# Row gathers written out one by one, with a semaphore, a sum, a relu and a matmul wait for each

## The chip, the cores and the metric

The kernel runs on one core of one Trainium2 chip. The metric is the device time of one execution in microseconds (us), the median of several runs.

## What is computed

One layer of a graph network, followed by a mixture of experts, on 1250 nodes of 512 features with 20000 edges (float32). The change lies in the edge part of the graph layer:

```python
# xn = layernorm(x);  src, dst: 20000 node numbers, dst is sorted
msg = relu(xn[src] + edge_attr)                       # (20000, 512)
agg = segment_sum(msg, dst, num_segments=1250)        # (1250, 512)
h   = xn + agg
h   = relu(h @ W1 + b1) @ W2 + b2
x1  = x + batchnorm(xn + h)
# then: layernorm, router with 8 experts and top-2, silu(g) * u, down projection
out = x1 + moe(layernorm(x1))
```

## The kernel before

**Staging.** The kernel first normalises the rows of x (xn), writes them to a DRAM tensor (xn_rows), and turns the edge indices so that the indices of a step lie along the partitions (srcT, dstT). Then comes the edge stage, and behind it the two layers of the graph network, the batch norm, the router and the experts with their weights. Each engine has its own program; they meet at semaphores only.

**The edge stage.** Edges are handled in 40 steps of 512 (STEP), four row tiles (J = 4) of 128 edges to a step; the last step has 32 edges in one tile. Buffers of five steps go round in a ring (RING = 5), r being the place in the ring and g the step. For each step

- SP loads 512 rows of edge_attr into ea[r] with one transfer of 1 MB (L255), once the step five back has been through PE (s_step);
- POOL (gathers, L348 to L356) copies the step's indices from srcT to idx[r] (L349), waits for its own copy, and issues four indirect transfers (L354), each of which fetches 128 rows of xn_rows by 128 indices to xg[r, :, j, :]. All four raise one semaphore, s_xg[r]. Ahead of the copy it waits for the sum of the step five back (s_sum; L365 and L369), which has read the buffer;
- DVE (add, L674) waits for ea[r] and for all four gathers, and adds them in one instruction of 128x2048 (L678);
- ACT (relu, L443) applies the relu in place, in one instruction of 128x2048 (L445);
- PE (segment, L1079) multiplies each tile by a one-hot matrix of its dst numbers and so sums the rows of one node. A step is multiplied once for every tile of 128 nodes that its sorted dst numbers touch (a unit; lo to hi). PE waits for the relu once per unit (s_msg) and for the one-hot tile per matmul (s_hot). DVE writes the one-hot tiles (L702) and adds the product of the unit before to agg (L693).

The order on DVE is written out by hand: the one-hot tiles and products of step g, then the sum of step g + 2 (`segment(g)`, then `add(g + 2)`). The engines' loops run over seven rounds of the ring and write out the last round; POOL also writes out the first.

**Behind the stage.** SP issues the loads of W1 and W2 behind the last edge rows. DVE finishes agg, PE turns it (L1035) and the first layer begins.

Of the kernel before, what the change touches and what calls it, by code (L numbers as in the profile page):

```python
# [8 lines left out]
I32 = mybir.dt.int32  # L9
ALU = mybir.AluOpType  # L10
ACT = mybir.ActivationFunctionType
AX = mybir.AxisListType

P = 128
# [5 lines left out]
def gnn_moe_program(nc, x, src, dst, edge_attr, W1, b1, W2, b2, gamma, beta,  # L20
# [9 lines left out]
    NX, _, H = w_gate.shape  # L30
# [4 lines left out]
    J = 4  # L35
    STEP = P * J
    NFULL = E // STEP
    TAILP = E - NFULL * STEP
    NSTEP = NFULL + 1
    RING = 5  # L40
    ROUNDS = NSTEP // RING
# [23 lines left out]
    xn_dram = nc.dram_tensor("xn_rows", [N, D], F32, kind="Internal").ap()  # L65
# [4 lines left out]
    with ExitStack() as ctx:  # L70
        def sb(name, shape, dt=F32):
            return ctx.enter_context(nc.sbuf_tensor(name, shape, dt))

        def sem(name):
            return ctx.enter_context(nc.semaphore(name))
# [7 lines left out]
        def at(name, offset, shape, dt=F32):  # L83
            return nc.alloc_sbuf_tensor_at(name, [P, *shape], dt, offset=base + offset)
# [15 lines left out]
        ea = at("ea", O_G, [RING, J, D])  # L100
        xg = at("xg", O_G + 40 * KB, [RING, J, D])
# [35 lines left out]
        stats = sb("stats", [P, NT, 6])  # L137
        dstT = sb("dstT", [P, NSTEP, J])
        srcT = sb("srcT", [P, NSTEP, J], I32)
        idx = sb("idx", [P, RING, J], I32)  # L140
        span = sb("span", [NSTEP, 2])
        span_i = sb("span_i", [1, 2, NSTEP], I32)
        span_f = sb("span_f", [1, 2, NSTEP])
# [47 lines left out]
        def sems(names):  # L191
            return [sem(n) for n in names.split()]
# [6 lines left out]
        s_vec, s_w12h, s_w12l, s_dve = sems("s_vec s_w12h s_w12l s_dve")  # L199
        s_w12 = [sem(f"s_w{i}") for i in (1, 2)]  # L200
        s_ea = [sem(f"s_ea{r}") for r in range(RING)]
        s_xg = [sem(f"s_xg{r}") for r in range(RING)]
        s_idxc, s_idxr, s_sum, s_msg, s_step = sems("s_idxc s_idxr s_sum s_msg s_step")
        s_hot, s_seg, s_acc, s_agg = sems("s_hot s_seg s_acc s_agg")
        s_tr, s_trh, s_trl = sems("s_tr s_trh s_trl")
        s_l1, s_u, s_uh, s_ul, s_l2, s_l2c = sems("s_l1 s_u s_uh s_ul s_l2 s_l2c")
# [22 lines left out]
        def flag(engine, row, n):  # L229

            n = bass.ds(n, 1) if not isinstance(n, int) else slice(n, n + 1)
            return engine.value_load(tile_v[0:1, row, n], min_val=0, max_val=1)
# [96 lines left out]
        @block.gpsimd  # L329
        def _(pool):  # L330
            pool.memset(ident[:, :], 0.0).then_inc(s_zero, 1)
            pool.memset(before[:, :], 1.0).then_inc(s_zero, 1)
            pool.memset(ones[:, :], 1.0).then_inc(s_zero, 1)
            pool.memset(y_sb[:, :], 0.0).then_inc(s_zero, 1)
            pool.memset(slot_i[:, :], 0).then_inc(s_zero, 1)
            pool.wait_ge(s_zero, 3)
            pool.affine_select(out=ident[:, :], in_=ident[:, :], compare_op=ALU.not_equal, fill=1.0, base=0,
                               pattern=[[-1, P]], channel_multiplier=1).then_inc(s_const, 1)

            pool.affine_select(out=before[:, :], in_=before[:, :], compare_op=ALU.is_gt, fill=0.0, base=0,  # L340
                               pattern=[[1, P]], channel_multiplier=-1).then_inc(s_const, 1)
            pool.iota(node_i[:, :], pattern=[[1, NP]], base=0, channel_multiplier=0).then_inc(s_const, 1)
            pool.iota(tok_i[:, :], pattern=[[P, NT]], base=0, channel_multiplier=1).then_inc(s_const, 1)
            pool.iota(em8_i[:, :], pattern=[[1, NX]], base=-NX, channel_multiplier=0).then_inc(s_const, 1)

            def gathers(g, count, r, parts=P, width=J):  # L348
                pool.tensor_copy(idx[:, r, :], srcT[:, bass.ds(g, 1), :].rearrange("p a j -> p (a j)")  # L349
                                 ).then_inc(s_idxc, 1)  # L350
                pool.wait_ge(s_idxc, count)
                pool.sem_inc(s_idxr, 1)
                for j in range(width):
                    pool.indirect_dma_start(xg[0:parts, r, j, :], None, xn_dram[:, :],  # L354
                                            bass.IndirectOffsetOnAxis(ap=idx[0:parts, r, j:j + 1], axis=0)
                                            ).then_inc(s_xg[r], 16)  # L356

            pool.wait_ge(s_idx, 1)
            pool.wait_ge(s_xnd, 16 * len(GROUPS))
            for r in range(RING):  # L360
                gathers(r, r + 1, r)
            with pool.Fori(1, ROUNDS - 1) as i:
                for r in range(RING):
                    g = i * RING + r
                    pool.wait_ge(s_sum, g - RING + 1)  # L365
                    gathers(g, g + 1, r)
            for r in range(RING):
                g = NSTEP - RING + r
                pool.wait_ge(s_sum, g - RING + 1)  # L369
                if g < NFULL:  # L370
                    gathers(g, g + 1, r)
                else:
                    gathers(g, g + 1, r, TAILP, 1)


            pool.wait_ge(s_sloti, 1)
            pool.wait_ge(s_x2d, 32)
            def rows_of(n):
                pool.indirect_dma_start(rows[:, n % RROWS, :], None, x2_dram[:, :],  # L379
                                        bass.IndirectOffsetOnAxis(ap=slot_i[:, n:n + 1], axis=0)  # L380
                                        ).then_inc(s_rows, 16)
                pool.wait_ge(s_rows, 16 * (n + 1))
                pool.sem_inc(s_rrdy, 1)

            def add_results(n):

                pool.wait_ge(s_ysb, n + 2)
                pool.wait_ge(s_added, 16 * (n + 1))
                pool.indirect_dma_start(sum_dram[:, :], bass.IndirectOffsetOnAxis(ap=target[:, n:n + 1], axis=0),  # L389
                                        y_sb[:, :], None, compute_op=ALU.add).then_inc(s_added, 16)  # L390

            for n in range(RROWS):
                rows_of(n)
            pool.dma_start(sum_dram[NP:NP + P, :], y_sb[:, :]).then_inc(s_added, 16)
            pool.wait_ge(s_sum0, 32)
            pool.wait_ge(s_target, 1)
            for n in range(SLOTS):
                if n < SURE:
                    add_results(n)
                else:  # L400
                    with pool.If(flag(pool, 2, n)):
                        add_results(n)
                if n + RROWS <= SLOTS:
                    pool.wait_ge(s_rcur, n + 1)
                    rows_of(n + RROWS)
            last = pool.value_load(last_i[0:1, 0:1], min_val=SURE - 1, max_val=SLOTS - 1)
            pool.wait_ge(s_added, last * 16 + 32)
            pool.sem_inc(s_all, 1)
# [3 lines left out]
        def _(act):  # L412
# [28 lines left out]
                    act.copy(xnT[:, c, :, :], ps[:, 2 + c % 2, :].rearrange("p (k n) -> p k n", k=KD)  # L441
                             ).then_inc(s_xntc, 1)
            def relu(r, count, width=J):  # L443
                act.wait_ge(s_sum, count)
                act.activation(ea[:, r, 0:width, :], ea[:, r, 0:width, :], ACT.Relu).then_inc(s_msg, 1)  # L445

            with act.Fori(0, ROUNDS - 1) as i:
                for r in range(RING):
# [1 line left out]
            for r in range(RING):  # L450
                g = NSTEP - RING + r
# [15 lines left out]
            for n, (lo, w) in enumerate(CHUNKS):  # L467
                for m in range(KD):
                    i = n * KD + m
# [31 lines left out]
            for half in (0, 1):  # L501
                a, b = half * HALF, (half + 1) * HALF
# [82 lines left out]
        def _(dve):  # L585
# [88 lines left out]
            def add(r, count, width=J):  # L674

                dve.wait_ge(s_ea[r], count * 16)
                dve.wait_ge(s_xg[r], count * 16 * J - 16 * (J - width))
                dve.tensor_tensor(ea[:, r, 0:width, :], ea[:, r, 0:width, :], xg[:, r, 0:width, :], ALU.add  # L678
                                  ).then_inc(s_sum, 1)

            unit = dve.alloc_register("unit")
            behind = dve.alloc_register("behind")
# [41 lines left out]
            for r in range(RING):  # L724
                g = NSTEP - RING + r
# [82 lines left out]
            for half in (0, 1):  # L808
                a, b = half * HALF, (half + 1) * HALF
# [222 lines left out]
        def _(pe):  # L1032
# [46 lines left out]
            def segment(g, r, count, width=J):  # L1079
                lo, hi = (pe.value_load(span_v[0:1, k, bass.ds(g, 1)], min_val=0, max_val=NT - 1) for k in (0, 1))  # L1080
                with pe.Fori(lo, hi + 1) as k:
                    u = pe.snap(unit, min_val=1, max_val=NSTEP * NT)
                    pe.wait_ge(s_msg, count)
                    pe.wait_ge(s_acc, u)
                    acc = ps[:, bass.ds(u % 2, 1), :].rearrange("p a d -> p (a d)")
                    parts = P if width == J else TAILP
                    for j in range(width):
                        pe.wait_ge(s_hot, u * J - (J - 1) + j)
                        pe.matmul(acc, onehot[0:parts, j, :], ea[0:parts, r, j, :], start=(j == 0),  # L1089
                                  stop=(j == width - 1)).then_inc(s_seg, J // width)  # L1090
                    pe.reg_add(unit, unit, 1)

                pe.matmul(ps[:, 2, 0:1], ident[:, :], ident[:, 0:1], start=True, stop=True).then_inc(s_step, 1)
# [5 lines left out]
            for r in range(RING):  # L1099
                g = NSTEP - RING + r  # L1100
# [198 lines left out]
```

## Time and profile before

| | |
|---|---|
| runs | 896.22, 902.43, 903.16 us |
| median | 902.43 us |
| profiled execution, span | 901.0 us |
| mean granted TensorE clock | 0.927 |
| edge stage on POOL, first to last gather's start | 26.53 to 311.73 us |
| edge rows and gathers, each | 41 MB |

The span is the time from the first to the last instruction of one profiled execution; the profile holds no other time of that execution. Busy time counts an instruction from start to end, waits inside it included; "idle before" is the time in which the engine stood still ahead of an instruction, put down to what ended it. "issue" is a wait for which the profile shows no releaser.

### The profile page before, as it was taken

The page shows a single profiled execution, that of the slowest core. Times are in us where ns is not written, and L with a number is a line of the kernel's source. Part 1 is how long each engine was busy: PE and PEld are TensorE (multiplying, and loading weights), DVE is VectorE, ACT ScalarE, POOL GpSimd, SP SyncE. Part 2 cuts the span into 40 slices and gives each one's busy share as a digit, 9 for nine tenths or more (in the row PEclk, how much of TensorE's full clock was granted, in tenths as well). Part 3 has the DMA queues.
Part 4 walks back from the last instruction along what each step waited for, and adds up shares of the span by engine and source line. Part 5 has one row for each costly group of instructions (what it writes and reads, how often), then busy time and mean ns, then how long its engine had stood idle before and what let it go on. Part 6 is the DMA issues. An engine that isn't in the chain of part 4 may idle for free.

```text
span 901.0 us, 12144 instructions
## 1 busy us (share of the span) xinstructions
PE 757.6 (84%) x3154; PEld 547.1 (61%) x3155; DVE 470.1 (52%) x753; ACT 278.6 (31%) x290; POOL 305.7 (34%) x264
## 2 busy tenths in 40 slices
PE   1466657767797779999599999999999999999992
PEld 0223323333343348878378788888888888888882
DVE  7445455555565654475772646353454635345420
ACT  2413222132222235244133334253233524323310
POOL 1677777777677600000022122211212221131110
PEclk9778978898898999997599999999999999999997
DMA  8777888788888701116254737343463624445004
GB/s 306 274 254 274 310 302 281 249 308 297 275 284 274 280 1 47 42 52 224 74 195 132 228 116 223 90 155 114 140 210 117 209 77 156 140 128 174 12 12 137
DMA packets 48538, 161.59 MB, mean 179 GB/s; under 512 B 5950, under 2 KB 5966, under 8 KB 43480
## 3 DMA queue, kind: packets, MB, share of 16 engines
q1 hardware_dynamic: 26048, 98.52, 29.8%
q0 software_dynamic: 18288, 54.87, 21.3%
q10 hardware_dynamic: 4184, 7.99, 2.5%
q8 instruction: 8, 0.13, 0.1%
q14 instruction: 10, 0.08, 0.0%
HBM read 146.99 MB, written 16.92 MB: 182 GB/s over the span
## 4 chain that ended last, share of the span: by engine, by line
PE 47%; POOL 20%; issue 17%; DMA 8%; DVE 4%; DVEq 1%; POOLq 1%; ACT 1%
POOL xg L354 17%; PE ps L1041 13%; PE ps L1045 13%; PE ps L1043 13%; DMA rows<-x_rows,slot_i 4%; PE ps L1035 4%; POOL idx L349 3%; DMA sum_rows<-y_sb,target 2%; PE ps L1089 1%; PE ps L1184 1%; PE ps L1154 1%; DVE stats L613 1%; DMA xg<-xn_rows,idx 1%; DMA xn_rows<-xn 1%; DMA x_sb<-in_x_dram 1%
## 5 line engine op out<-in xcount | busy, mean ns | idle before, releaser
L1089 PE MATMUL ps<-ea,onehot 128*128 128x512 f32 (+1 forms) x386 | 206.3, 688 | 87.9 <-DVE onehot L702 87.7
L354 POOL DMA_INDIRECT xg<-xn_rows,idx x157 | 191.9, 1222 | 69.8 <-issue 38.4
L1089 PEld LDWEIGHTS ps<-ea,onehot 128*128 128x128 f32 (+1 forms) x386 | 81.4, 220 | 181.8 <-issue 170.3
L389 POOL DMA_INDIRECT sum_rows<-y_sb,target x24 | 52.4, 2184 | 318.2 <-DVE y_sb L940 318.2
L678 DVE TENSOR_TENSOR ea<-ea,xg 128x2048 f32<-128x2048 f32 (+1 forms) x40 | 90.0, 2251 | 106.2 <-DMA xg<-xn_rows,idx 106.2
L445 ACT ACTIVATE ea<-ea 128x2048 f32<-128x2048 f32 (+1 forms) x40 | 75.2, 1879 | 215.6 <-DVE ea L678 215.6
L1041 PE MATMUL ps<-gu_h,rT_h 128*128 128x512 f32 x384 | 106.0, 398 | 1.9 <-DVE rT_l L920 1.5
L1043 PE MATMUL ps<-gu_l,rT_h 128*128 128x512 f32 x384 | 103.3, 391 | 0.0
L1045 PE MATMUL ps<-gu_h,rT_l 128*128 128x512 f32 x384 | 102.8, 389 | 0.0
L927 DVE TENSOR_TENSOR hid<-hid,ps 128x512 f32<-128x512 f32 x48 | 30.8, 682 | 121.7 <-ACT hid L532 121.7
L379 POOL DMA_INDIRECT rows<-x_rows,slot_i x28 | 32.2, 1149 | 168.3 <-DVE slot_i L898 133.7
L829 DVE TENSOR_TENSOR gu_l<-raw,gu_h 128x2048 fp32r<-128x2048 f32 x32 | 73.1, 2291 | 27.2 <-ACT gu_h L482 24.1
L1043 PEld LDWEIGHTS ps<-gu_l,rT_h 128*128 128x128 f32 x384 | 72.6, 189 | 15.6
L1045 PEld LDWEIGHTS ps<-gu_h,rT_l 128*128 128x128 f32 x384 | 72.1, 188 | 15.0
L1041 PEld LDWEIGHTS ps<-gu_h,rT_h 128*128 128x128 f32 x384 | 70.8, 189 | 16.2 <-DVE rT_l L920 1.7
L532 ACT ACTIVATE hid<-ps 128x512 f32<-128x512 f32 x48 | 26.1, 596 | 168.8 <-PE ps L1045 168.8
L1041 PE MATMUL ps<-dn_h,hidT_h 128*128 128x512 f32 x192 | 77.3, 403 | 0.0
L1045 PE MATMUL ps<-dn_h,hidT_l 128*128 128x512 f32 x192 | 75.2, 392 | 0.0
L1043 PE MATMUL ps<-dn_l,hidT_h 128*128 128x512 f32 x192 | 74.8, 390 | 0.0
L482 ACT CAST gu_h<-raw 128x2048 fp32r<-128x2048 f32 x32 | 61.0, 1913 | 39.3 <-PE ps L1045 26.0
L702 DVE TENSOR_TENSOR onehot<-node,dstT 128x128 f32 (+1 forms) x193 | 46.9, 287 | 24.3 <-PE ps L1089 24.0
L940 DVE TENSOR_SCALAR y_sb<-ps,w_slot 128x512 f32<-128x512 f32 x24 | 18.0, 750 | 70.7 <-PE ps L1045 62.1
(194 smaller groups left out, 867.4 us busy)
## 6 DMA issues: line engine op xcount, KB each, us to landing
ea<-in_edge_attr_dram SPq DMA_DIRECT2D x39, 1024.0 KB, 6.7
raw<-in_L_ffn_w_gate_dram SPq DMA_DIRECT2D x32, 512.0 KB, 3.9
raw<-in_L_ffn_w_up_dram SPq DMA_DIRECT2D x32, 512.0 KB, 4.8
raw<-in_L_ffn_w_down_dram SPq DMA_DIRECT2D x32, 512.0 KB, 4.7
x_rows<-xn ACTq DMA_DIRECT2D x2, 1280.0 KB, 7.1
sum_rows<-x_sb ACTq DMA_DIRECT2D x2, 1280.0 KB, 6.6
xg<-xn_rows,idx POOLq DMA_INDIRECT x157, 5.4
out_dram<-sum_rows SPq DMA_DIRECT2D x1, 2496.0 KB, 9.2
```

The source lines that it names most:

```text
L354: pool.indirect_dma_start(xg[0:parts, r, j, :], None, xn_dram[:, :], bass.IndirectOffsetOnAxis(ap=idx[0:parts, r, j:j + 1], axis=0)).then_ ...
L389: pool.indirect_dma_start(sum_dram[:, :], bass.IndirectOffsetOnAxis(ap=target[:, n:n + 1], axis=0), y_sb[:, :], None, compute_op=ALU.add). ...
L445: act.activation(ea[:, r, 0:width, :], ea[:, r, 0:width, :], ACT.Relu).then_inc(s_msg, 1)
L482: act.copy(gu_h[k][:, :], raw[:, k % SRING, :]).then_inc(s_guh, 1)
L678: dve.tensor_tensor(ea[:, r, 0:width, :], ea[:, r, 0:width, :], xg[:, r, 0:width, :], ALU.add).then_inc(s_sum, 1)
L702: dve.tensor_tensor(onehot[:, j, :], node[:, bass.ds(k * P, P)], dstT[:, bass.ds(g, 1), j].broadcast_to([P, P]), ALU.is_equal).then_inc(s_ ...
L829: dve.tensor_tensor(gu_l[k][:, :], raw[:, k % SRING, :], gu_h[k][:, :].bitcast(F32), ALU.subtract).then_inc(s_gul, 1)
L1035: return pe.transpose(ps[0:cols, bank, c0:c0 + parts], source, ident[0:parts, 0:parts])
L1041: pe.matmul(o, lh, rh, start=first, stop=False, skip_group_check=True)
L1043: pe.matmul(o, lh, rl, start=False, stop=False, skip_group_check=True)
L1045: ins = pe.matmul(o, ll, rh, start=False, stop=last, skip_group_check=True)
L1089: pe.matmul(acc, onehot[0:parts, j, :], ea[0:parts, r, j, :], start=(j == 0), stop=(j == width - 1)).then_inc(s_seg, J // width)
```

## The change

POOL's loop is written out in Python: 157 gathers with fixed step and place. The indices are read from srcT itself, so the copy into idx, the tensor idx and the two semaphores behind the copy go. Each gather of 128 rows has its own semaphore s_xg[r][j], and its own wait for the sum of the tile that used its buffer before. The sum, the relu and PE's wait for the relu are made once for each tile j in place of once for four; s_sum and s_msg now count tiles, four to a step (the last step's single tile raises them by four).

```diff
-        idx = sb("idx", [P, RING, J], I32)
-        s_xg = [sem(f"s_xg{r}") for r in range(RING)]
-        s_idxc, s_idxr, s_sum, s_msg, s_step = sems("s_idxc s_idxr s_sum s_msg s_step")
+        s_xg = [[sem(f"s_xg{r}_{j}") for j in range(J)] for r in range(RING)]
+        s_sum, s_msg, s_step = sems("s_sum s_msg s_step")
...
-            def gathers(g, count, r, parts=P, width=J):
-                pool.tensor_copy(idx[:, r, :], srcT[:, bass.ds(g, 1), :].rearrange("p a j -> p (a j)")
-                                 ).then_inc(s_idxc, 1)
-                pool.wait_ge(s_idxc, count)
-                pool.sem_inc(s_idxr, 1)
+            def gathers(g, parts=P, width=J):
                 for j in range(width):
-                    pool.indirect_dma_start(xg[0:parts, r, j, :], None, xn_dram[:, :],
-                                            bass.IndirectOffsetOnAxis(ap=idx[0:parts, r, j:j + 1], axis=0)
-                                            ).then_inc(s_xg[r], 16)
+                    if g >= RING:
+                        pool.wait_ge(s_sum, (g - RING) * J + j + 1)
+                    pool.indirect_dma_start(xg[0:parts, g % RING, j, :], None, xn_dram[:, :],
+                                            bass.IndirectOffsetOnAxis(ap=srcT[0:parts, g, j:j + 1], axis=0)
+                                            ).then_inc(s_xg[g % RING][j], 16)
...
-            for r in range(RING):
-                gathers(r, r + 1, r)
-            with pool.Fori(1, ROUNDS - 1) as i:
-                for r in range(RING):
-                    g = i * RING + r
-                    pool.wait_ge(s_sum, g - RING + 1)
-                    gathers(g, g + 1, r)
-            for r in range(RING):
-                g = NSTEP - RING + r
-                pool.wait_ge(s_sum, g - RING + 1)
+            for g in range(NSTEP):
                 if g < NFULL:
-                    gathers(g, g + 1, r)
+                    gathers(g)
                 else:
-                    gathers(g, g + 1, r, TAILP, 1)
+                    gathers(g, TAILP, 1)
...
             def relu(r, count, width=J):
-                act.wait_ge(s_sum, count)
-                act.activation(ea[:, r, 0:width, :], ea[:, r, 0:width, :], ACT.Relu).then_inc(s_msg, 1)
+                for j in range(width):
+                    act.wait_ge(s_sum, count * J - (J - 1) + j)
+                    act.activation(ea[:, r, j, :], ea[:, r, j, :], ACT.Relu).then_inc(s_msg, J // width)
...
                 dve.wait_ge(s_ea[r], count * 16)
-                dve.wait_ge(s_xg[r], count * 16 * J - 16 * (J - width))
-                dve.tensor_tensor(ea[:, r, 0:width, :], ea[:, r, 0:width, :], xg[:, r, 0:width, :], ALU.add
-                                  ).then_inc(s_sum, 1)
+                for j in range(width):
+                    dve.wait_ge(s_xg[r][j], count * 16)
+                    dve.tensor_tensor(ea[:, r, j, :], ea[:, r, j, :], xg[:, r, j, :], ALU.add
+                                      ).then_inc(s_sum, J // width)
...
-                    pe.wait_ge(s_msg, count)
                     pe.wait_ge(s_acc, u)
                     acc = ps[:, bass.ds(u % 2, 1), :].rearrange("p a d -> p (a d)")
                     parts = P if width == J else TAILP
                     for j in range(width):
                         pe.wait_ge(s_hot, u * J - (J - 1) + j)
+                        pe.wait_ge(s_msg, count * J - (J - 1) + j)
```

## Rows read from the trace of the kernel before

**Rows 1.** The chain that ended last, the whole span: shares by engine and by line.

```profile
PE 47%; POOL 20%; issue 17%; DMA 8%; DVE 4%; DVEq 1%; POOLq 1%; ACT 1%
POOL xg L354 17%; PE ps L1041 13%; PE ps L1045 13%; PE ps L1043 13%; DMA rows<-x_rows,slot_i 4%; PE ps L1035 4%; POOL idx L349 3%; DMA sum_rows<-y_sb,target 2%; PE ps L1089 1%; PE ps L1184 1%; PE ps L1154 1%; DVE stats L613 1%; DMA xg<-xn_rows,idx 1%; DMA xn_rows<-xn 1%; DMA x_sb<-in_x_dram 1%
```

**Rows 2.** Waits, 25 to 318 us: waiter, releaser, total us, times, longest us.

```profile
ACT ea L445 <- DVE ea L678: 211.6, 39, 10.2
...
DVE ea L678 <- DMA xg<-xn_rows,idx: 106.2, 27, 10.5
PE ps L1089 <- DVE onehot L702: 87.3, 27, 11.2
```

**Rows 3.** POOL's groups, 25 to 318 us: busy, mean ns, idle before, releasers.

```profile
L354 POOL DMA_INDIRECT xg<-xn_rows,idx x157 | 191.9, 1222 | 69.8 <-issue 38.4 <-POOL idx L349 31.4
L349 POOL COPY idx<-srcT 128x4 int32 (+1 forms) x40 | 25.5, 638 | 21.7 <-DMA xn_rows<-xn 21.5
```

**Rows 4.** POOL's timeline: the first and the last gather (start, duration).

```profile
26.53 1.29 POOL L354 DMA_INDIRECT xg<-xn_rows,idx  x1 [0.92 <-POOL idx L349]
...
311.73 0.90 POOL L354 DMA_INDIRECT xg<-xn_rows,idx  x1 [0.82 <-POOL idx L349]
```

**Rows 5.** POOL's timeline: one undisturbed step, and the next one's copy.

```profile
237.13 0.19 POOL L349 COPY idx<-srcT 128x4 int32 x1
238.10 0.97 POOL L354 DMA_INDIRECT xg<-xn_rows,idx  x1 [0.79 <-POOL idx L349]
239.38 0.95 POOL L354 DMA_INDIRECT xg<-xn_rows,idx  x1 [0.30 <-issue]
240.63 0.95 POOL L354 DMA_INDIRECT xg<-xn_rows,idx  x1 [0.30 <-issue]
241.88 0.95 POOL L354 DMA_INDIRECT xg<-xn_rows,idx  x1 [0.30 <-issue]
242.84 1.51 POOL L349 COPY idx<-srcT 128x4 int32 x1
```

**Rows 6.** Timeline of all engines: a gather beside a sum on DVE.

```profile
79.85 2.29 DVE L678 TENSOR_TENSOR ea<-ea,xg 128x2048 f32<-128x2048 f32 x1 [6.61 <-DMA xg<-xn_rows,idx]
79.94 3.03 POOL L354 DMA_INDIRECT xg<-xn_rows,idx  x1 [0.30 <-issue]
...
82.16 0.94 DVE L702 TENSOR_TENSOR onehot<-node,dstT 128x128 f32 x4
...
82.98 0.19 POOL L349 COPY idx<-srcT 128x4 int32 x1
```

**Rows 7.** DVE's groups by form, 25 to 318 us: the sums of four tiles.

```profile
L678 DVE TENSOR_TENSOR ea<-ea,xg 128x2048 f32<-128x2048 f32 x39 | 89.3, 2291 | 106.2 <-DMA xg<-xn_rows,idx 106.2
```

**Rows 8.** Timeline: the last step's sum and relu of one tile.

```profile
322.16 0.68 DVE L678 TENSOR_TENSOR ea<-ea,xg 128x512 f32<-128x512 f32 x1
322.88 0.63 ACT L445 ACTIVATE ea<-ea 128x512 f32<-128x512 f32 x1 [3.95 <-DVE ea L678]
```

**Rows 9.** The chain that ended last, 205 to 212 us: start, us, what.

```profile
209.06 0.03 POOLq L365
...
209.20 0.09 POOL xg L354
```

**Rows 10.** The chain that ended last, the end of the stage.

```profile
308.05 6.55 DMA xg<-xn_rows,idx
...
314.69 0.34 DVE ea L678
...
315.07 0.19 DVEq L697
...
316.90 0.07 DVE onehot L702
```

**Rows 11.** DMA queues, 26 to 316 us: packets, MB, share of 16 engines.

```profile
q0 software_dynamic: 12512, 40.97, 43.1%
q1 hardware_dynamic: 6432, 40.96, 38.0%
```

**Rows 12.** Six microseconds of dense transfers: last three columns clock, DMA share, GB/s.

```profile
110.00:116.00 6.00, 1.83 (x6) 0.78 (x5) 0.54 (x1) 0.00 (x0) 4.29 (x6) 0.86 1.01 414
```

## The prediction

> **What bounds the kernel now.** I read the chain that ended last first. POOL has 20% of it, line 354 (the gathers) alone 17%, so the edge stage, where gathers and edge rows are summed and scattered, is set by the engine that issues the gathers [rows 1]. Next come the waits inside that stage. ACT stands 211.6 us for DVE's sum, DVE stands 106.2 us for the gathers to land, PE stands 87.3 us for DVE's one-hot tiles [rows 2]: everybody waits, in a row, and the row begins at the gathers. Third, POOL's own groups: the idle time ahead of its gathers is "issue" and its own index copy, never DVE, so POOL never stood on a sum [rows 3]. POOL is the pace of the stage.
>
> The stage's length on POOL goes from the start of the first gather, 26.53, to that of the last, 311.73: 285.2 us for 156 intervals [rows 4]. It divides into four things.
> - In an undisturbed step a gather takes 0.95 us with 0.30 us behind it, so 1.25 us from start to start; 156 of them are 195.0 us. The index copy takes 0.19 us and the gather behind it starts 0.79 us after it, where 0.30 would be usual: 0.68 us a step, 39 steps, 26.5 us [rows 5].
> - Stalls. The gather at 79.94 takes 3.03 us; a DVE sum started at 79.85, just ahead of it, and ended at 82.14. The gather ends 0.83 us after the sum, that is, it did nearly all its work once the sum was over, although four one-hot tiles followed on DVE at once [rows 6]. All gathers together are busy for 191.9 us, against 157 x 0.949 = 149.0; the 40 copies for 25.5 against 40 x 0.20 = 8.0 [rows 3, 5]. The stalls are 42.9 + 17.5 = 60.4 us, 1.55 us for each of 39 sums.
> - What remains of "issue": 38.4 - 118 x 0.30 = 3.0 us [rows 3], which I put to the loop's control.
>
> 195.0 + 26.5 + 60.4 + 3.0 = 284.9, within 0.3 us of the 285.2 measured.
>
> **The change part by part.**
>
> *Copy, its wait and the loop.* 26.5 + 3.0 us leave POOL's row, and all of that lies on the path, since POOL never waits. What is left has a floor of 195.0 us plus stalls.
>
> *Sums of a quarter.* A full sum is 2.29 us [rows 7]. The only one of one row tile, in the last step, is 0.68 us, and its relu 0.63 [rows 8]; four make 2.72 and 2.52 us. On DVE that is 0.43 x 39 = 17 us more, hidden in the 106.2 us in which it waits for gathers; on ACT it lies in 211.6 us of waiting [rows 2]. If that cover were gone, it would cost the 17 us.
>
> The stall per gather changes with it. A gather started t behind a sum's start is late by (sum - t + 0.83) - 0.95. For 2.29 us and t spread over one interval of 1.25 us the mean is 2.17 - 0.62 = 1.55, just what the rows gave. For 0.68 us only t below 0.56 delays it, so the mean is 0.56 x 0.56 / 2 / 1.25 = 0.125 us a sum: 157 sums, 20 us. Nothing in the trace shows four short sums running back to back, so this has bounds: 0 if sums and gathers never meet, 60 us if four in a row hold POOL as one long sum does. I take 20, because in [rows 6] POOL got in at the border between two DVE instructions that followed each other without a gap. POOL then needs 195 + 20 = 215 us (195 to 255).
>
> The Trainium skill (SBUF — State Buffer, Who interferes with whom) says that a DVE instruction with two SBUF inputs excludes a GpSimd instruction that reads SBUF, for the whole instruction, whichever starts first. The trace agrees for one long sum, 3.03 us against 0.95. Taken alone, the rule would let the total lock time, which grows by 17 us, decide, and it speaks against this change; rival B prices that.
>
> *A wait ahead of each gather.* The wait asks for a sum 20 gathers back. At 209.06 POOL's sequencer passes line 365, the wait for the next step's sum, while the second gather of the present step has yet to start at 209.20: it runs ahead of its engine, so a wait that is already satisfied costs nothing [rows 9]. If it is not satisfied, the 0.79 us behind the copy is the price, 0.49 us more for each gather [rows 5]. I take nothing: a gather lands some 6.55 us after its issue [rows 10], about five gathers later, and the ring allows 20. Behind the waiting instruction only further gathers queue; DVE waits for those.
>
> *A matmul's wait on its own relu.* DVE writes the one-hot tiles of a step behind the sum for the step two later, so the relus they belong to were done a step earlier, and PE's idle time ends with the one-hots [rows 2]. A finer relu wait brings nothing forward: 0, and the added waits lie in PE's 87.3 us. The same holds at the end of the stage. The last full sum starts at 314.69, but behind its first 0.34 us the chain runs through DVE's sequencer (line 697, register loads), and the one-hots come at 316.90, 2.21 us behind the sum's start [rows 10]. A last sum of 0.68 us looks like 1.6 us gained; the sequencer's work is late next, so I count 0 (bounds 0 and 1.6).
>
> *The transfers.* When POOL gets quicker, the DMA engines have the same bytes in less time. Gathers took 43.1% and edge rows 38.0% of 16 engines over 290 us: 235 us of packet time for 40.97 + 40.96 MB [rows 11]. At the best rate of six microseconds, 414 GB/s at a full share [rows 12], 81.93 MB need 198 us. So the DMA needs 198 to 235 us, and I take 235, because packets of both queues were in flight together when that sum was measured, as they will be. The Trainium skill (SBUF — State Buffer, A bandwidth-pool intuition that's wrong) gives about 358 GB/s between HBM and a core; by it the same bytes would be an estimated 229 us; the trace's 414 over six microseconds stands above it, and its 285 us stage below.
>
> *Sum.* The stage is as long as the later of POOL (215) and DMA (235). DVE, without its waits for gathers, would need 285.2 - 106.2 + 17 = 196 us, so it isn't late next [rows 2]. 285.2 - 235 = 50 us off. Everything behind the stage keeps its time. The profile gives a span of 901.0 us, and the median of the runs, 902.43, is 1.4 above it, which I add back: 901.0 - 50 + 1.4 = 852 us.
>
> **The rivals.**
>
> *A, the transfers don't bind:* packets overlap better when they are dense, as in [rows 12], and POOL alone is the limit: 215 us, 70 off, 832 us. For it: POOL has never yet filled the DMA, share 0.81 on average over the stage by [rows 11]. Against it: 414 GB/s has been held for six microseconds only.
>
> *B, the short sums hold POOL as much as the long ones:* 195 + 60 = 255 us, 30 off, 872 us. For it: DVE often has several landed gathers at once behind a one-hot series. Against it: the border in [rows 6].
>
> *C, gathers and sums lock in phase:* each gather starts just behind a sum of 0.68 us that an earlier gather's landing has started; it then takes 0.68 + 0.83 + 0.30 = 1.81 us. 156 of these are 282 us, 3 off: 899 us, no change. Against it: landings are paced by transfers and spread more than a short sum lasts; one landing at 6.55 us is 5.2 intervals, no whole number.
>
> *D, slower: the wait ahead of each gather drains POOL's queue* as the wait behind the copy does, 0.49 us for each: 156 x (1.25 + 0.49) + 20 = 291 us, 6 more than now, and with the 60 us of stalls 331, 46 more: 908 to 948 us, say 910. It decides from the point at which POOL is 20 gathers ahead of the sums; before, it never waited for one [rows 3]. An edit that does nothing at all isn't possible here, since the copies are on the path.
>
> **How the numbers follow.** Forecast 0.50, A 0.18, B 0.20, C 0.07, D 0.05. The time is the forecast's, 852. The range takes in A and B with their widths, 831 to 878 us, and leaves out C and D. One per cent, 9 us, is about what a measurement of this kernel tells from no change. Faster by over 1%: 0.50 + 0.18 + 0.20 = 0.88; within 1%: 0.07; slower: 0.05.
>
> **What would show it.** Right: POOL has no index copy; gathers 1.25 us apart except beside sums; sums of about 0.68 us; no gather longer than about 1.6 us; the stage some 50 us shorter; DMA share near 1 in it; DVE still waiting for gathers. Wrong: gathers of 2 us and more (B), mean interval of 1.8 us with every gather near 1.5 (C), idle time of POOL put down to DVE's sums (D), DMA share well below 1 with POOL gapless (A). The sum fails if DVE or PE turns out late: DVE waiting for edge rows or PE at a lower granted clock would give back part of the 50 us.

## The result and the profile after

The changed kernel takes 826.6 us (median of four runs, 825.6 to 828.88), the kernel before beside it 899.33 us; the ratio is 0.918, 95% interval 0.913 to 0.924. The forecast was 852 us, its range 831 to 878. The direction was right, the size too small by a third: 73 us came off where 50 had been expected.

The profiled execution of the changed kernel has a span of 827.1 us, 73.9 less than that of before. First its chain, shares by engine and by line (the lines are those of the changed kernel: the gathers are L351, the sums L668, the one-hot tiles L692, the stage's matmuls L1079).

```profile
PE 69%; issue 8%; DMA 8%; DVE 7%; POOL 4%; DVEq 2%; ACT 1%; POOLq 0%
PE ps L1031 16%; PE ps L1035 16%; PE ps L1033 16%; PE ps L1079 13%; PE ps L1025 5%; DMA xg<-xn_rows,srcT 4%; POOL xg L351 3%; DMA sum_rows<-y_sb,target 2%; PE ps L1174 1%; DVE ea L668 1%; DVE onehot L692 1%; DVEq L687 1%; DMA rows<-x_rows,slot_i 1%; PE ps L1144 1%; DVE stats L602 1%
```

Against [rows 1], POOL fell from 20% of the chain to 4%, and the stage's matmuls rose from 1% to 13%. Next the waits of the edge stage, 20 to 260 us:

```profile
ACT ea L434 <- DVE ea L668: 123.3, 51, 8.9
...
POOL xg L351 <- issue: 41.8, 137, 0.3
PE ps L1079 <- DVE onehot L692: 36.2, 25, 10.4
...
DVE ea L668 <- DMA xg<-xn_rows,srcT: 17.3, 12, 5.3
...
POOL xg L351 <- DVE ea L668: 5.8, 19, 0.3
```

DVE now waits 17.3 us for gathers, where it waited 106.2 [rows 2]. POOL has 19 waits put down to a sum, none longer than the usual 0.30 us between gathers, so they cost nothing. POOL's group of gathers (busy, mean ns, idle before):

```profile
L351 POOL DMA_INDIRECT xg<-xn_rows,srcT x157 | 158.9, 1012 | 69.0 <-issue 41.8 <-DMA xn_rows<-xn 21.5 <-DVE ea L668 5.8
```

The copies are gone, and the gathers' 191.9 us of [rows 3] are 158.9: with 149.0 for 157 undisturbed ones, 9.9 us of stalls are left of 60.4. POOL's timeline has the first and the last gather, to be held against [rows 4]:

```profile
25.20 1.45 POOL L351 DMA_INDIRECT xg<-xn_rows,srcT  x1 [21.47 <-DMA xn_rows<-xn]
...
230.75 0.88 POOL L351 DMA_INDIRECT xg<-xn_rows,srcT  x1 [0.30 <-issue]
```

156 intervals in 205.6 us, 79.6 less than before. How a gather now stands beside the sums is seen in the timeline of all engines, which merges DVE's four sums into one line:

```profile
73.85 2.49 DVE L668 TENSOR_TENSOR ea<-ea,xg 128x512 f32<-128x512 f32 x4
...
74.49 1.46 POOL L351 DMA_INDIRECT xg<-xn_rows,srcT  x1 [0.30 <-issue]
...
76.26 0.94 DVE L692 TENSOR_TENSOR onehot<-node,dstT 128x128 f32 x4
```

The four sums of 0.69 us begin (2.49 - 0.69) / 3 = 0.60 us apart, so the second runs from 74.45 to 75.14. The gather that starts just inside it ends at 75.95, 0.81 us behind the second sum's end, and not 0.83 us behind the end of the fourth (76.34), as [rows 6] would give for one long sum.

The end of the stage has the last sums of four tiles, last matmuls and last product added (the same execution's timeline):

```profile
243.67 2.49 DVE L668 TENSOR_TENSOR ea<-ea,xg 128x512 f32<-128x512 f32 x4
...
246.57 7.13 PE L1079 MATMUL ps<-ea,onehot 128*128 128x512 f32 x16
...
258.89 0.69 DVE L683 TENSOR_TENSOR agg<-agg,ps  x1 [0.54 <-PE ps L1079]
```

From the last gather's start to the last product 28.1 us pass. Before it was 18.4: there the last product started at 330.12, in a row like this one. So the ledger of the span is 79.6 (POOL's row) + 1.3 (first gather earlier) - 9.7 (a longer end) = 71.2 us at the stage's end, and 2.7 more behind it: 73.9.

Most of the longer end stands on PE. Before, the chain that ended last stayed with POOL's gathers to 308.05 [rows 10]. In the changed kernel the last gather's transfer in it starts at 124.41 and takes 11.37 us to land; from there to the end of the stage the chain runs mostly through the stage's matmuls and holds no gather (start, us, what; two stretches of the chain):

```profile
124.41 11.37 DMA xg<-xn_rows,srcT
...
138.24 9.30 PE ps L1079 x16
...
231.37 3.70 PE ps L1079 x8
...
246.58 7.12 PE ps L1079 x16
```

Of the 28.1 us behind the last gather's start, matmuls hold 19.1. So in the changed kernel POOL's row is on this chain only up to about 125 us, and PE sets the pace of the rest.

The transfers, 24 to 260 us (packets, MB, share of 16 engines), and two stretches of the stage (the last three columns are clock, DMA share, GB/s):

```profile
q0 software_dynamic: 12512, 40.97, 47.1%
q1 hardware_dynamic: 6432, 40.96, 43.5%
```

```profile
190.00:200.00 10.00, 9.69 (x26) 4.59 (x25) 7.74 (x20) 4.26 (x8) 7.76 (x8) 1.00 1.02 406
...
210.00:220.00 10.00, 9.26 (x25) 4.32 (x25) 8.61 (x21) 4.87 (x8) 7.56 (x8) 1.00 1.02 404
```

The rate of [rows 12], 414 GB/s over six microseconds, is not quite reached for long, but nearly: of the 20 windows of ten microseconds from 30 to 230, 14 lie between 396 and 407 GB/s. PE is busy 9.69 and 9.26 us of ten in the two shown, at the full clock (1.00 of 2.4 GHz).

### The profile page after: what moved, and what is told of

Read it like the earlier page. It is cut to its first block, busy times and chain, and to the rows that moved or that the text cites. A ratio compares the mean times of both kernels' runs of the same rounds, so it can differ in the third digit from the quotient of the medians.

```text
span 827.1 us, 12416 instructions
## 1 busy us (share of the span) xinstructions
PE 735.5 (89%) x3154; PEld 538.8 (65%) x3155; DVE 479.5 (58%) x870; ACT 299.2 (36%) x407; POOL 246.6 (30%) x224
## 4 chain that ended last, share of the span: by engine, by line
PE 69%; issue 8%; DMA 8%; DVE 7%; POOL 4%; DVEq 2%; ACT 1%; POOLq 0%
PE ps L1031 16%; PE ps L1035 16%; PE ps L1033 16%; PE ps L1079 13%; PE ps L1025 5%; DMA xg<-xn_rows,srcT 4%; POOL xg L351 3%; DMA sum_rows<-y_sb,target 2%; PE ps L1174 1%; DVE ea L668 1%; DVE onehot L692 1%; DVEq L687 1%; DMA rows<-x_rows,slot_i 1%; PE ps L1144 1%; DVE stats L602 1%
## 5 line engine op out<-in xcount | busy, mean ns | idle before, releaser
L1079 PE MATMUL ps<-ea,onehot 128*128 128x512 f32 (+1 forms) x386 | 185.5, 629 | 36.9 <-DVE onehot L692 36.2
L351 POOL DMA_INDIRECT xg<-xn_rows,srcT x157 | 158.9, 1012 | 69.0 <-issue 41.8
L1079 PEld LDWEIGHTS ps<-ea,onehot 128*128 128x128 f32 (+1 forms) x386 | 73.4, 198 | 119.1 <-issue 114.6
L434 ACT ACTIVATE ea<-ea 128x512 f32<-128x512 f32 x157 | 96.2, 630 | 123.7 <-DVE ea L668 123.3
L668 DVE TENSOR_TENSOR ea<-ea,xg 128x512 f32<-128x512 f32 x157 | 99.5, 686 | 17.5 <-DMA xg<-xn_rows,srcT 17.3
L819 DVE TENSOR_TENSOR gu_l<-raw,gu_h 128x2048 fp32r<-128x2048 f32 x32 | 73.1, 2291 | 26.2 <-ACT gu_h L471 23.5
L692 DVE TENSOR_TENSOR onehot<-node,dstT 128x128 f32 (+1 forms) x193 | 47.8, 291 | 33.1 <-PE ps L1079 23.9
```

Source lines behind the costliest of these rows:

```text
L351: pool.indirect_dma_start(xg[0:parts, g % RING, j, :], None, xn_dram[:, :], bass.IndirectOffsetOnAxis(ap=srcT[0:parts, g, j:j + 1], axis=0 ...
L434: act.activation(ea[:, r, j, :], ea[:, r, j, :], ACT.Relu).then_inc(s_msg, J // width)
L668: dve.tensor_tensor(ea[:, r, j, :], ea[:, r, j, :], xg[:, r, j, :], ALU.add).then_inc(s_sum, J // width)
L692: dve.tensor_tensor(onehot[:, j, :], node[:, bass.ds(k * P, P)], dstT[:, bass.ds(g, 1), j].broadcast_to([P, P]), ALU.is_equal).then_inc(s_ ...
L819: dve.tensor_tensor(gu_l[k][:, :], raw[:, k % SRING, :], gu_h[k][:, :].bitcast(F32), ALU.subtract).then_inc(s_gul, 1)
```

## The experiments

Two theories stood against each other. *L, the lock:* POOL's row sets the stage, and it got shorter because the copy with its wait went and because a short sum holds a gather up for less. *F, the finer hand-over:* DVE, ACT and PE start on the first row tile of a step earlier, since each has its own semaphore.

**One part alone: the gathers written out.** Sum, relu, matmul wait and the gathers' semaphore stay those of before.

```diff
...
-                pool.tensor_copy(idx[:, r, :], srcT[:, bass.ds(g, 1), :]...).then_inc(s_idxc, 1)
-                pool.wait_ge(s_idxc, count)
...
+                if g >= RING:
+                    pool.wait_ge(s_sum, g - RING + 1)
                 for j in range(width):
...
-            with pool.Fori(1, ROUNDS - 1) as i:
...
+            for g in range(NSTEP):
```

> One part alone: gathers written out, no index copy, no loop on POOL; four gathers still share one semaphore, sum, relu and matmul wait are those of before. Theory L (POOL's row: the copy with its wait is 26.5 us, the loop's control 3, and the sums hold the gathers up for 60 us in all; the finer sums shorten only the last of these): the stalls stay near 60 us, POOL's row from first to last gather falls from 285 to about 255, time about 30 us below before, near 870 us. Rival F (the finer semaphores bring the gain, since DVE can start on the first gather of a step; POOL's own row matters little): under 10 us of gain, 890 us or more.

Measured: 863.8 us, ratio 0.958 (0.950 to 0.965). POOL's row is 250.9 us (first gather 25.26, last 276.19).

```profile
L351 POOL DMA_INDIRECT xg<-xn_rows,srcT x157 | 204.2, 1301 | 69.1 <-issue 47.6 <-DMA xn_rows<-xn 21.5
```

204.2 - 149.0 = 55.2 us of stalls remain. The row lost 34.3 us, 5.2 of them stalls and 29.1 copy and loop, where the working had 29.5. L holds for the row; its time of 870 is 6 us too long, and in the profile 8 of the 40 us gained lie behind the stage (last section). F, with under 10 us of gain, misses.

**The other part alone: quarter sums,** with loop, copy and the common semaphore as before. s_sum now counts four to a step, and POOL and ACT wait for that count.

```diff
...
                 dve.wait_ge(s_xg[r], count * 16 * J - 16 * (J - width))
-                dve.tensor_tensor(ea[:, r, 0:width, :], ea[:, r, 0:width, :], xg[:, r, 0:width, :], ALU.add
-                                  ).then_inc(s_sum, 1)
+                for j in range(width):
+                    dve.tensor_tensor(ea[:, r, j, :], ea[:, r, j, :], xg[:, r, j, :], ALU.add
+                                      ).then_inc(s_sum, J // width)
```

> The other part alone: loop, index copy and one semaphore for four gathers as before, but DVE adds in four instructions of one row tile back to back, behind one wait. Theory L: a gather gets in at each border between two sums, stalls fall from 60 us to 10 to 20, POOL's row to 235 to 245 us, time 40 to 50 us below before, 850 to 860 us. Rival F: no gain, within 5 us of before, since the sums still wait for the last gather of four. Rival B of the prediction (four short sums hold POOL like a long one): stalls stay near 60 us, no gain.

Measured: 866.3 us, ratio 0.958 (0.950 to 0.966); POOL's row 252.8 us.

```profile
L354 POOL DMA_INDIRECT xg<-xn_rows,idx x157 | 172.5, 1099 | 69.7 <-issue 37.4 <-POOL idx L349 31.4 <-DVE ea L679 0.9
L349 POOL COPY idx<-srcT 128x4 int32 (+1 forms) x40 | 12.5, 313 | 20.9 <-DMA xn_rows<-xn 20.7
```

Here 23.5 + 4.5 = 28 us of stalls remain of 60.4, more than the 10 to 20 that L named; the row is 8 us above L's range and the time some 6; F and rival B of the prediction, both with no gain, miss by far more. A part of the rest is a few gathers that didn't get in at a border, of which one stands in the timeline of all engines:

```profile
105.12 2.49 DVE L679 TENSOR_TENSOR ea<-ea,xg 128x512 f32<-128x512 f32 x4
...
105.73 3.51 POOL L354 DMA_INDIRECT xg<-xn_rows,idx  x1 [0.30 <-issue]
...
107.53 0.89 DVE L703 TENSOR_TENSOR onehot<-node,dstT 128x128 f32 x4
```

It ends at 109.24, 0.82 us behind the last one-hot tile, as if the rest of the four sums and the four one-hot tiles had held it as one. Five gathers of this execution took 3.07 to 3.51 us, and all five end 0.81 to 0.82 us behind the last of four one-hot tiles; they hold 12.2 of the 28 us. In the changed kernel no gather took more than 1.46 us. Why these five missed the borders is open.

**Both parts, nothing finer.** Written out and quarter sums, but one semaphore for four gathers, one relu and one matmul wait. It is the first kernel with the edit of the second, and was measured twice.

> Gathers written out and sums of a quarter together, but four gathers still share one semaphore, so the four sums run back to back behind the last gather of a step; one relu, one matmul wait per step. Theory L1 (the lock is shorter per sum, and it doesn't matter when the sums come): stalls near 10 us as in the changed kernel, POOL's row near 206 us, time within 4 us of the changed kernel with one relu (823). Theory L2 (four sums back to back hold POOL more often than four spread out by their own semaphores): stalls of 20 to 28 us as in the run with quarter sums only, POOL's row 216 to 224 us, 830 to 842 us.

> The kernel with both parts and nothing finer, again, beside the changed kernel: theory L (per-gather semaphores, relus and matmul waits bring nothing): within 4 us of the changed kernel or below it. Rival F: 5 us or more above it.

Measured: 823.4 us, and in the second series 826.5 beside 825.1 for the changed kernel; ratios 0.910 (0.905 to 0.915) and 0.917 (0.911 to 0.922). POOL's row is 203.3 and 202.5 us. The first one's POOL group:

```profile
L351 POOL DMA_INDIRECT xg<-xn_rows,srcT x157 | 156.6, 998 | 68.6 <-issue 46.9 <-DMA xn_rows<-xn 21.1 <-DVE ea L667 0.6
```

7.6 us of stalls, fewer than in the changed kernel. L1 holds and L2 misses: two of the change's parts give all its gain, and the finer semaphores, relus and matmul waits none. On POOL's row the two parts together are worth more than their sum. The rows lost 34.3 and 32.4 us alone, 81.9 together; quarter sums took 32 us of stalls off beside the copies (60 to 28), and 48 without them (55 to 7.6). The times don't show this: 40 and 37 us alone, 79 together, because part of the shorter row is lost again at the stage's end and because the time behind the stage varies by 8 us.

**The changed kernel with one relu and one matmul wait.**

```diff
-                for j in range(width):
-                    act.wait_ge(s_sum, count * J - (J - 1) + j)
-                    act.activation(ea[:, r, j, :], ea[:, r, j, :], ACT.Relu).then_inc(s_msg, J // width)
+                act.wait_ge(s_sum, count * J)
+                act.activation(ea[:, r, 0:width, :], ea[:, r, 0:width, :], ACT.Relu).then_inc(s_msg, 1)
...
+                    pe.wait_ge(s_msg, count)
...
-                        pe.wait_ge(s_msg, count * J - (J - 1) + j)
```

> The changed kernel with two parts undone: one relu of four row tiles and one wait of PE for it per unit. Theory L: within 3 us of the changed kernel (827), as PE's idle time ends with the one-hot tiles. Rival F: 5 us or more slower than the changed kernel, since the finer relu is part of what lets PE start early.

Measured: 822.6 us (819.9 to 824.2), ratio 0.910 (0.904 to 0.916). The stage ends at 259.51, against 258.89: no change there. By the profiles the 4 us to the changed kernel's 826.6 lie behind the stage (last section), not in the relu. F misses.

**The changed kernel with a whole sum.**

```diff
                 for j in range(width):
                     dve.wait_ge(s_xg[r][j], count * 16)
-                    dve.tensor_tensor(ea[:, r, j, :], ea[:, r, j, :], xg[:, r, j, :], ALU.add
-                                      ).then_inc(s_sum, J // width)
+                dve.tensor_tensor(ea[:, r, 0:width, :], ea[:, r, 0:width, :], xg[:, r, 0:width, :], ALU.add
+                                  ).then_inc(s_sum, J)
```

> The changed kernel with one part undone: DVE waits for each of the four gathers' semaphores, then adds in one instruction of four row tiles. POOL's wait ahead of each gather, relu and matmul waits stay fine. Theory L: the long sums hold gathers up again, 55 to 60 us of stalls, POOL's row about 255 us, near 870 us, and equal within 3 us to the kernel that only writes the gathers out, because a satisfied wait ahead of each gather is free. If each such wait costs something on POOL, it is slower than that kernel by 157 times the cost (0.05 us each would be 8 us).

Measured: 862.1 us, ratio 0.956 (0.949 to 0.962), POOL's row 249.1 us with 53.4 us of stalls: the kernel that is only written out, within 2 us. The length of the sum is worth some 35 us of the change, and a satisfied wait ahead of each gather costs nothing that can be seen.

**Half sums.** Two instructions of two row tiles in the changed kernel.

```diff
...
+                    for h in (0, 2):
+                        dve.wait_ge(s_xg[r][h], count * 16)
+                        dve.wait_ge(s_xg[r][h + 1], count * 16)
+                        dve.tensor_tensor(ea[:, r, h:h + 2, :], ea[:, r, h:h + 2, :], xg[:, r, h:h + 2, :], ALU.add
+                                          ).then_inc(s_sum, 2)
...
```

> The changed kernel with sums of two row tiles (78 of some 1.2 us) in place of one, to see how the stall grows with the sum's length. Theory L, formula of the prediction: (length - 0.13) squared / 2.5 per sum, so 0.47 us x 78 = 37 us at most, about 20 if it is too high by half as for quarter sums; POOL's row 215 to 232 us, 835 to 852 us. If only the number of sums mattered and not their length, the stalls would halve to 5 us and the time would be 820 to 827.

Measured: 833.7 us, ratio 0.926 (0.921 to 0.932), POOL's row 218.4 us.

```profile
L351 POOL DMA_INDIRECT xg<-xn_rows,srcT x157 | 171.7, 1094 | 68.9 <-issue 39.6 <-DMA xn_rows<-xn 21.4 <-DVE ea L670 7.9
```

171.7 - 149.0 = 22.7 us. The row lies in L's range, the time 1 us below it. With whole, half and quarter sums the stalls are 53 to 55, 23 and 10 us: they follow the length of one sum, not the number of sums (39, 78, 157) nor DVE's total time in them, which grows (89.4, 93.6, 99.5 us).

**Fewer bytes.** From the second round of the ring on SP loads two of a step's four row tiles; the other two keep old contents, so the kernel leaves out part of the edge rows: 17.8 of 81.9 MB.

```diff
-            def load_edges(g, r):
-                sp.dma_start(ea[:, r, :, :],
+            def load_edges(g, r, w=J):
+                sp.dma_start(ea[:, r, 0:w, :],
...
-                    load_edges(g, r)
+                    load_edges(g, r, J // 2)
```

> The changed kernel, but from the second round of the ring on SP loads only two of the four row tiles of a step's edge rows (the other two keep old contents, so this leaves out a quarter of the stage's bytes). Theory P (the stage is paced by POOL's row early and by PE late; the transfers keep up at 400 GB/s): POOL's row stays 205 us within 4, the stage's end (last product added, 258.9 us) moves by less than 4 us. Theory D (the transfers bind, as the prediction had it): gathers land in 5 to 6 us in place of 7.9 and the stage ends 8 us or more earlier.

Measured in one run: 825.0 us. POOL's row is 205.8 us, unmoved; the stage's end is at 254.10, 4.8 us earlier; a gather lands in 5.5 us. The transfers, 24 to 260 us:

```profile
q0 software_dynamic: 12512, 40.97, 53.2%
q1 hardware_dynamic: 6432, 23.14, 27.8%
```

The row's part of theory P holds, and the end lies between P's 4 us and D's 8: the transfers do not pace the gathers, but their later landing (7.9 us in the changed kernel) may cost up to 5 us at the end. The gathers' packets are the same 12512 in all three kernels. They took 43.1% of 290 us before [rows 11], 125 us; 47.1% of 236 us in the changed kernel, 111 us; and 53.2% of 236 us here, 126 us. They took least where the transfers were densest (283, 347 and 272 GB/s over these stretches), so packet time isn't a fixed price.

**One node tile per step.** The second units of a step are left out on DVE and PE, so part of the sums over nodes is missing.

```diff
-                with dve.Fori(lo, hi + 1) as k:
+                with dve.Fori(lo, lo + 1) as k:
...
-                with pe.Fori(lo, hi + 1) as k:
+                with pe.Fori(lo, lo + 1) as k:
```

> The changed kernel with one node tile per step only (second units of a step left out on DVE and PE, so part of the sums over nodes is missing). Theory P (PE and DVE are late in the second half, 28 us pass between the last gather's start and the last product): POOL's row stays about 205 us, that distance falls to about 11 us, the stage ends some 15 us earlier. Rival (POOL or transfers bind to the end): only the two second units behind the last gather go, 7 us, and the distance falls to about 20 us.

Measured in one run: 823.4 us; POOL's row 207.8 us. The last product starts 18.0 us behind the last gather, and 7.6 us earlier than in the changed kernel:

```profile
251.29 0.69 DVE L683 TENSOR_TENSOR agg<-agg,ps  x1 [0.54 <-PE ps L1079]
```

The distance of 18.0 lies between the 11 and the 20 named, nearer to the rival, and the 15 us at the stage's end that P asked for did not come. Leaving the second units out was worth 10 us of the distance, two units behind the last gather among them. The chain that ended last now holds gathers up to a transfer that starts at 225.94 and takes 9.62 us to land.

**Steps in reverse order,** on the kernel with both parts and nothing finer. The 39 full steps are taken from the highest node numbers down: PE turns the indices with a permutation, and SP's loads are written out.

```diff
...
+            for g in range(NSTEP):
+                r, at0 = g % RING, (NFULL - 1 - g if g < NFULL else g) * STEP
...
-                    last = turn(bank, j * NSTEP, ids_f[:, t, :].rearrange("g (p j) -> g j p", j=J)[:, j, :], NSTEP)
+                    last = permuted(bank, j * NSTEP, ids_f[:, t, :].rearrange("g (p j) -> g j p", j=J)[:, j, :])
...
```

> Written-out gathers and quarter sums as in the run of both together, and the 39 full steps taken in reverse order of dst, so that the steps that touch two node tiles, which lie close together at the high node numbers, come first and the steps with one tile last (the indices are turned with a permutation in place of the identity, SP's loads are written out). Theory P (PE and DVE are late behind the last gather because the two-tile steps come last; POOL's row stays): POOL's row 203 to 208 us, distance from the last gather's start to the last product falls from 27 to 28 us to about 16, stage and time some 10 us shorter than the same kernel in the old order. Rival (the order doesn't matter, since what PE loses early it does not get back: POOL's ring of five steps fills and POOL then waits for sums): POOL's row grows by as much as the distance shrinks, time within 3 us.

Measured: 821.2 us (812.8 to 823.7), ratio 0.912 (0.906 to 0.917), beside 826.5 for the same kernel in the old order and 825.1 for the changed kernel, whose intervals overlap with it. In its profile POOL's row is 203.4 us, and the last product starts 21.1 us behind the last gather, at

```profile
249.59 0.69 DVE L681 TENSOR_TENSOR agg<-agg,ps  x1 [0.54 <-PE ps L1082]
```

that is 6.5 us earlier than in the old order (256.12 in the same series). The rival misses, the row didn't grow; P has the direction, and somewhat over half the size. Here, too, the chain holds gathers nearly to the end; the last transfer starts at 227.19 and takes 10.52 us to land. By its median it is the shortest of the kernels with the whole computation, but the times alone don't tell it from the changed kernel.

**The changed kernel again,** beside the two of that series.

> The changed kernel again, on the same chip as the two others, for comparison: 822 to 829 us.

Measured: 825.1 us (819.9 to 832.1), POOL's row 206.0 us, last product at 256.96.

## Why the prediction was wrong, step by step

*What bounds, and the copy.* That POOL's row paces the stage of before was right, and so was the price of copy and loop: 29.1 us measured alone, 29.5 worked out.

*The wait ahead of each gather, the finer relu and matmul waits.* Counted at 0 and measured at 0: the wait by the run with a whole sum, relu and matmul waits together by the run with one relu.

*Stalls of quarter sums.* Worked out as 20 us, bounds 0 and 60; measured 9.9. The mechanism, a gather held to the next border between two DVE instructions, is the one measured in the doses of 54, 23 and 10 us. The term was mis-sized: it let 157 sums meet gathers singly, while they mostly run four in a series of 2.49 us, in which two gathers start. In the changed kernel's timeline the first gather to start beside a series was held by more than 0.05 us in 35 of 41 series, 8.5 us in all; the 32 that started later in a series lost 0.4 us together. A gather that was held ends some 0.82 us behind a border, and the next starts 0.30 us later; with borders 0.60 us apart that is 0.08 us ahead of one, by an estimate from these rows, so the next is hardly held. That the borders don't always help (rival B) is seen in the run with quarter sums alone.

*The transfers: the step that failed.* "I take 235, because packets of both queues were in flight together when that sum was measured, as they will be." The packet time of before was taken for work that the DMA engines have to do. It fell to 90.6% of 236 = 214 us for the same bytes, and POOL's gathers were issued in 206 us. The lower bound of that step, 198 us at 414 GB/s, was nearly the one to take: at the 396 to 407 GB/s of most windows 81.93 MB need an estimated 201 to 207 us. Taking away 17.8 MB did not move POOL's row. The Trainium skill (SBUF — State Buffer, A bandwidth-pool intuition that's wrong) gives about 358 GB/s, from which the prediction had an estimated 229 us; the trace of this one core doesn't agree, with windows at 404 and 406 GB/s.

*Nothing late next: a second miss.* DVE's 196 us were summed and called short enough; PE's were not summed, though PE turning out late was named as a sign of being wrong. The stage's matmuls of before and of the changed kernel (busy, mean ns, idle before):

```profile
L1089 PE MATMUL ps<-ea,onehot 128*128 128x512 f32 x384 | 205.2, 689 | 87.5 <-DVE onehot L702 87.3
```

```profile
L1079 PE MATMUL ps<-ea,onehot 128*128 128x512 f32 x384 | 184.4, 629 | 36.9 <-DVE onehot L692 36.2 <-ACT ea L434 0.3
```

With 80 small matmuls of 11.2 us, PE's row of before was above the 215 us given to POOL. It got 21 us shorter with the same work: before, the granted clock swings between 0.52 and 1.00 from one window of ten microseconds to the next, and in the changed kernel it is 1.00 from 150 to 270. Nine of the 40 steps touch two node tiles, and PE multiplies seven of these from 160 us on. There PE is busy 9.2 us of ten or more, and 9.7 us of POOL's 79.6 were lost behind the last gather. One tile per step gives 10 us of the distance back, reverse order 7, and they overlap with up to 5 us of later landing. How these shares divide isn't settled.

*The sum.* 50 us were forecast. Without the DMA's term, rival A's sum (POOL alone, 70 off, 832 us) has POOL's row right but for the stalls, and not the end of the stage, which PE sets. That its time is only 5 us off is luck: it missed by 10 us in the stalls on one side and by 10 us of a longer end on the other, which nearly cancel. The range ended at 831 because nothing was added below A's own time for its stalls, whose lower bound was 0.

## What to carry to other kernels

When an engine paces a stage without a gap, price its row instruction by instruction and sum every other engine's row beside it; and let another resource cap the gain only if a stretch of the trace shows it refusing more; a busy share or packet time at a low rate is no floor. Here a gather issued by GpSimd was held by a sum with two SBUF operands that had started before it (3.03 us beside a sum of 2.29, 0.95 alone), so cutting the sum in four paid though it made DVE slower, as DVE had time to spare. Once the pace has gone to another engine, look at the order of the work: arrears that collect in the last steps stay in the time.

## What the runs showed of the hardware

The time behind the stage comes in two lengths, whatever was changed in the stage. From the last product to the gather of the experts' first rows it is 115.8 to 118.2 us in some executions (before, the changed kernel, quarter sums only, both parts twice, fewer bytes, one node tile, reverse order) and 107.8 to 109.8 in others (written out only, whole sum, one relu, half sums, the changed kernel again). The windows show where: the same work, from 80 us behind the last product's start, in the changed kernel and in its second profile (columns: stretch, sum, PE, PEld, DVE, ACT, POOL busy, granted clock, DMA share, GB/s).

```profile
338.89:348.89 10.00, 9.35 (x63) 8.96 (x62) 5.26 (x16) 4.26 (x8) 0.00 (x0) 0.76 0.84 308
348.89:358.89 10.00, 10.00 (x47) 9.45 (x46) 3.58 (x3) 1.87 (x2) 0.00 (x0) 0.50 0.59 218
358.89:368.89 10.00, 2.73 (x21) 2.49 (x21) 6.45 (x32) 3.48 (x4) 0.00 (x0) 0.50 0.30 105
```

```profile
336.96:346.96 10.00, 9.35 (x83) 9.04 (x81) 6.00 (x17) 4.63 (x9) 0.00 (x0) 1.00 0.83 306
346.96:356.96 10.00, 4.70 (x47) 4.40 (x46) 7.60 (x24) 3.23 (x5) 0.00 (x0) 0.80 0.89 324
```

The matmuls here, 80 of the router's among them, are 131 in the first profile and 130 in the second. With the granted clock falling to the lower level of 1.2 GHz (0.50) they keep PE busy for 22.08 us; at 2.4 GHz (1.00), held for the first ten microseconds, for 14.05. In both PE was busy 9.3 us of ten or more, at 1.00, in the 70 us ahead, and 9.35 in the first ten shown, so what lets the clock fall in one of them is open. That is 8 us between two executions of one kernel, as much as the smaller effects here, which is why the parts were judged by POOL's row and the stage's end rather than by the time.

Not expected either: 396 to 407 GB/s from HBM into SBUF, half of it in gathers of 2 KB rows, in 14 of 20 windows of ten microseconds.
